# A constant of 4 bytes per partition becomes 64 bytes, and every buffer allocated behind it moves by 60 bytes

### What does this kernel compute?

```python
x = x + L0_ffn(L0_cond(x))   # routed low-rank product, 8 experts of rank 16
x = x + L1_ffn(L1_cond(x))   # quantized 1024x1024 product with outlier columns
x = x + L2_ffn(L2_cond(x))   # 1024x1024 base product + top-2 of 16 experts of rank 64
x = x + L3_ffn(L3_cond(x))   # relu(x up)^2 down + latent experts, then layer norm:

h = relu(einsum('bsh,hi->bsi', hidden_states, up_w)) ** 2
shared_out = einsum('bsi,ih->bsh', h, down_w)
...
return _layernorm(shared_out + routed_out, ln_gamma, ln_beta)   # (x-mu)*rsqrt(var+1e-5)*gamma+beta
```

### What was edited?

`eps`, which holds the 1e-5 of the layer norm, is 1 fp32 value per partition before and 16 values after. Its only reader takes the first of them. GpSimd fills it once with a memset. Everything allocated behind it starts 60 bytes later in each partition: 4 bytes past a multiple of 64 before, at a multiple after, but for layer 0's `l0_wa`, `l0_wb` and `taps0` (36 past before, 32 after).

```diff
@@ -1559,7 +1559,7 @@
-                act.activation(root[:, T:T + 1], ssq[:, T:T + 1], ACT.Sqrt, bias=eps[:], scale=1.0 / D).then_inc(rooted, 1)
+                act.activation(root[:, T:T + 1], ssq[:, T:T + 1], ACT.Sqrt, bias=eps[:, 0:1], scale=1.0 / D).then_inc(rooted, 1)
@@ -1821,7 +1821,7 @@
-        K["eps"] = s.sb("eps", [P, 1])
+        K["eps"] = s.sb("eps", [P, 16])
```

### What did one profiled run look like?

One profiled execution on the slowest core, in us unless ns is written; L12 is line 12 of the kernel. 1 busy time (PEld: TensorE's weight loads), 2 busy tenths in 40 slices (PEclk: granted clock), 3 DMA queues, 4 the chain that ended last, 5 costly groups with the idle time before them and its releaser, 6 DMA issues.

```text
span 1853.8 us, 22240 instructions
## 1 busy us (share of the span) xinstructions
PE 1741.4 (94%) x8396; PEld 1412.5 (76%) x8396; DVE 824.0 (44%) x1453; ACT 459.5 (25%) x694; POOL 340.2 (18%) x186
## 2 busy tenths in 40 slices
PE   7899847999799999999999999999999999999997
PEld 3578736878678888888668888888777888888876
DVE  4256578985524433443323333333272333333326
ACT  2344323433311111111132222221123222222212
POOL 1000011234223333333311111111201111111110
PEclk9899978999899999999999999999999999999999
DMA  8377323566533223332751111111292111111114
GB/s 308 95 193 191 114 71 124 180 194 220 207 97 117 93 95 106 117 93 83 200 178 56 46 46 45 45 45 46 98 333 69 46 46 46 45 45 45 46 57 159
DMA packets 126803, 205.80 MB, mean 111 GB/s; under 512 B 14436, under 2 KB 82092, under 8 KB 126124
## 3 DMA queue, kind: packets, MB, share of 16 engines
q1 hardware_dynamic: 109716, 158.41, 26.8%
q0 software_dynamic: 11264, 27.27, 4.6%
q10 hardware_dynamic: 5760, 19.27, 3.2%
HBM read 143.01 MB, written 61.89 MB: 111 GB/s over the span
## 4 chain that ended last, share of the span: by engine, by line
PE 72%; DVE 6%; DMA 5%; SPq 1%; issue 1%; ACT 1%; POOL 0%; DVEq 0%; ACTq 0%
PE pd L1410 24%; PE pu L1410 24%; PE l_po L1410 18%; PE pf L1410 2%; DMA scratch_x<-l_x 2%; PE l_py L1384 1%; PE l_pr L1368 1%; DVE row_peak L836 1%; DMA l_base_lo<-scratch_y_lo 1%; SPq L446 1%; DMA l_B_raw<-in_l_B 1%; DMA scratch_y_lo<-y_out_lo 1%; PE l_pc L1334 1%; DVE y1T L861 1%; ACT row_mag L791 1%
## 5 line engine op out<-in xcount | busy, mean ns | idle before, releaser
L1410 PE MATMUL pu<-l_base_hi,up_hi 128*128 128x512 f32 x640 | 253.4, 396 | 0.0
L1410 PE MATMUL pu<-l_base_lo,up_hi 128*128 128x512 f32 x640 | 252.9, 395 | 0.0
L1410 PE MATMUL pu<-l_base_hi,up_lo 128*128 128x512 f32 x640 | 252.9, 395 | 0.0
L1410 PE MATMUL pd<-down_hi,hid_hi 128*128 128x512 f32 x640 | 250.1, 391 | 2.9 <-issue 2.9
L1410 PE MATMUL pd<-down_hi,hid_lo 128*128 128x512 f32 x640 | 249.5, 390 | 0.0
L1410 PE MATMUL pd<-down_lo,hid_hi 128*128 128x512 f32 x640 | 249.5, 390 | 0.0
L1533 POOL TENSOR_TENSOR down_lo<-raw,down_hi 128x1024 fp32r<-128x1024 f32 x40 | 100.4, 2511 | 716.4 <-ACT down_hi L1546 716.4
L1698 DVE TENSOR_TENSOR hid_lo<-hidden,hid_hi 128x512 fp32r<-128x512 f32 x64 | 44.8, 701 | 406.4 <-ACT hid_hi L1607 406.4
L1638 DVE TENSOR_TENSOR acc<-pd,acc 128x512 f32<-128x512 f32 x224 | 144.0, 686 | 56.4 <-PE pd L1410 53.5
L1601 ACT ACTIVATE hidden<-pu 128x512 f32<-128x512 f32 x64 | 38.3, 598 | 474.5 <-PE pu L1410 474.5
L1410 PEld LDWEIGHTS pd<-down_hi,hid_hi 128*128 128x128 f32 x640 | 120.1, 188 | 29.7 <-issue 3.7
(11 more groups left out here) (244 smaller groups left out, 2850.9 us busy)
## 6 DMA issues: line engine op xcount, KB each, us to landing
X<-scratch_x SPq DMA_DIRECT2D x256, 64.0 KB, 2.7
l_x<-scratch_x SPq DMA_DIRECT2D x32, 512.0 KB, 4.8
raw<-in_up SPq DMA_DIRECT2D x32, 512.0 KB, 3.5
raw<-in_down SPq DMA_DIRECT2D x32, 512.0 KB, 4.2
x_in<-in_x SPq DMA_DIRECT2D x16, 512.0 KB, 4.2
scratch_x<-x_in SPq DMA_DIRECT2D x16, 512.0 KB, 3.3
scratch_x<-l_x SPq DMA_DIRECT2D x16, 512.0 KB, 5.1
scratch_y2T<-y2T SPq DMA_DIRECT2D x16, 512.0 KB, 3.0
```

Of the source, the lines that this page charges most:

```text
L1410: mm = pe.matmul(out, lhs[a], rhs[b], start=first and n == 0, stop=last and n == len(pairs) - 1)
```

### What were the times without the change?

| | |
|---|---|
| median of 3 runs | 1857.82 us (1857.61 to 1861.25) |
| profiled execution | 1855.62 us, its span 1853.8 us |
| granted TensorE clock, mean | 0.973 |
| PE busy | 1741.4 us (94%), 8396 instructions |
| PEld (weight loads, beside PE) | 1412.5 us (76%) |
| DVE, ACT, POOL busy | 824.0, 459.5, 340.2 us |
| share of PE in the chain that ended last | 72% (pd 24%, pu 24%, l_po 18%) |
| DMA | 205.80 MB, mean 111 GB/s |

### What happened to the run time?

New time over old: 0.9967, so close to no change.

Over 20 interleaved runs of each, the changed kernel takes 1849.84 us in the median (1844.96 to 1852.80), the kernel before 1856.11 us (1849.22 to 1861.25). The ratio is 0.9967, 95% interval 0.9958 to 0.9976: faster by 0.33%, about 6.3 us. The profiled execution took 1852.80 us, its span 1851.0 us. In layer 3, where the gain will turn out to lie, the granted clock was 1.00 before and after (stretches 960 to 1250 us and 1400 to 1700 us), so the clock isn't the cause.

The account below looks back on a forecast made before the run. The prediction took TensorE, busy 94% of the span, as the limit through the pitch of its fp32r products. Gains of 9.2 us (`pu`) and 2.5 us (layer 2) gave 1857.8 - 11.7 = 1846 us, range 1825 to 1871 us.

Parts of the forecast that it names:

- a faster pitch of the fp32r products at unchanged instructions: Layers 2 and 3, fp32r products back to back on TensorE: they run at shorter intervals, 11.7 us in all; faster given 0.60.
- how the two operands stand to each other, not in where each starts: fp32r products: unequal offsets of moving operand and weights cost time, 233.3 against 228.5 or 230.0 ns; no large gain from absolute alignment.
- the offsets differed by 4 bytes before the change: Products of l_base before the change: moving operand at a multiple of 64, weights 4 bytes past one, 233.3 ns each.
- A cost of unequal offsets, which the change makes equal everywhere: Products of l_base: their 233.3 ns come from offsets unlike those of their weights; the change removes this, 11.7 us in all.
- 9.2 us from all 1920 products `pu` at 4.8 ns: Layer 3, 3 x 640 products of l_base with up weights: each gets 4.8 ns shorter, 9.2 us on the path.
- 2.5 us from 768 products of l_base in layer 2: Layer 2, three groups of 256 products of l_base: each gets 3.3 ns shorter, 2.5 us on the path.
- l_B with crT, the other pair of layer 2, had equal offsets: Layer 2, products of l_B and crT: both 4 bytes off before the change, 230.0 ns each, 11.04 us for 48.
- plain fp32 products do not care: Plain fp32 passes on TensorE: about 430 ns each with both operands aligned or both off, so no gain there.
- A few us more from loads and stores at aligned places: Layer 1, loads and stores that begin on multiples of 64: may shorten it by a few us, held by the low end.
- The strongest rival: Products of down and B: an aligned moving operand itself costs 233.3 ns, adding 11.7 us, about 1870 us; slower given 0.20.
- the third reading: fp32r products: the region of memory, not the offset, sets the pitch, leaving 1858 us; within 0.2% given 0.20.

### Why was the prediction right, and which of its steps failed?

The main cause of the measured outcome is one distance. The change brought `up1`, the second of the two buffers of weights that layer 3 takes in turn (`up0`, `up1`), to a multiple of 256 bytes from `l_base`, the operand that streams past them, and 24 such products (`pu` in the profile) then take 5.45 us and not 5.60. That holds for 40 of the 80 pieces of 24 products in layer 3: 6.0 us, where 6.3 us were measured (1856.1 to 1849.8). The kernel before with nothing but 32 bytes of padding ahead of `up1` took 1850.6 us, against 1855.8 us without it in runs beside it.

The direction came out as forecast partly by luck. The forecast counted in multiples of 64, and by that a constant of 128 bytes, which keeps every large buffer at a multiple of 64, should have gained as much. It took 1854.3 us against 1855.8 (interval 0.9976 to 1.0006): the shift of 32 bytes happened to complete a multiple of 256 for one pair, and 64 bytes more undid it.

- **That the time would fall, by a faster pitch of the fp32r products at unchanged instructions:** right. 1846 us was forecast, 1849.84 us measured, inside 1825 to 1871 us. The forecast gain was 11.7 us, the measured one 6.3 us.
- **That the cost lies in how the two operands stand to each other, not in where each starts:** right in kind. With every large buffer 32 bytes past a multiple of 64 and the distances unchanged, layer 3 ran with the same pieces of 5.60 and 5.45 us, 900.2 us from its first product `pu` to the end against 900.1.
- **That the offsets differed by 4 bytes before the change:** wrong. The allocator rounds starts to 32 bytes; they differed by 32.
- **"A cost of unequal offsets, which the change makes equal everywhere":** this is the step that failed. It took the unit to be 64 bytes. With all operands at multiples of 64 and l_base 64 or 128 bytes off its weights modulo 256, the pieces still took 5.57 to 5.60 us; with the buffers 256 or 512 bytes apart those of layer 3 took 5.44. Modulo 256 the change equalled only the pair of l_base with up1, not l_base with up0 or with `y2s`, its weights in layer 2.
- **9.2 us from all 1920 products `pu` at 4.8 ns:** mis-sized both ways. Half of them gained, and by 6.2 ns each (233.3 to 227.1): 6.0 us.
- **2.5 us from 768 products of l_base in layer 2:** did not come, 5.60 us for 24 before and 5.60 to 5.61 after; their distance went from 32 to 64.
- **That l_B with crT, the other pair of layer 2, had equal offsets and so served as the reference for those 2.5 us:** wrong. The two lay 64 bytes short of a multiple of 256 and paid for it too, though less: 11.04 us for 48 products, and 10.95 to 10.98 at a multiple.
- **That plain fp32 products do not care:** right as far as seen, 429 to 430 ns a product of 512 columns for operands a multiple of 512 bytes apart and for a pair 160 bytes past a multiple of 256. The change itself moved neither pair's distance, so it was no test of this.
- **A few us more from loads and stores at aligned places, for the low end of the range:** no run shows this term. Layer 3 alone accounts for 6.0 of the 6.3 us.
- **The strongest rival, that an aligned moving operand costs 233.3 ns by itself and the change makes the kernel slower:** did not happen; l_base stayed at its place and half of its products in layer 3 turned fast. Nor does the region of memory set the pitch, the third reading: a move of `up1` by 32 bytes was enough.

The pitch of these products thus depends on how TensorE's own two operands stand to each other. The Trainium skill, in "TensorE: Matmul & The Clock Gate", section "Step-by-step: what each phase is for", has the engine read the streaming operand and the next weights through two independent ports, so that loading weights does not steal read bandwidth from the running product. The runs sit badly with that where the distance is no multiple of 256: 233.3 against 226.7 ns a product in layer 3, at a granted clock of 1.00, though which two reads meet was not isolated. By the Trainium skill, "SBUF — State Buffer", section "SBUF: two separate sides", TensorE never waits for another engine. Nothing here speaks against it, as the pitch follows the distance of TensorE's own operands, but no run tests it by itself.

### What carries over to other kernels?

Where fp32r products with new weights each time run back to back, try the weights and the moving operand a multiple of 256 bytes apart in the partition. In this kernel that was worth 21.6 us (1834.2 against 1855.8) for a few hundred bytes, and a multiple of 64 for each of them was not enough. Look at the lengths of equal pieces in the chain: two lengths for the same form of product (5.60 and 5.45 us for 24) show a cost that no wait shows. Before reasoning from offsets, take them from the built program, since the allocator rounds, and an innocent buffer of 4 bytes moves everything behind it by 32. And read such a change from the stage that it acts on: the kernel with all buffers 32 bytes further on had the same gain in layer 3 and none in the total (1856.1 us).

### What did the runs show of the hardware?

- In layer 3 the products `pu` (l_base with up0 or up1) had two levels: 5.44 us for 24 is 226.7 ns, which is 544 cycles at 2.4 GHz for 512 columns, and 5.60 us is 233.3 ns, 560 cycles (5.58 to 5.60 us were measured). The upper level was measured at 32, 64, 128 and 224 bytes modulo 256. There a wrong distance costs about 16 cycles a product.
- The cost isn't the same everywhere. The products of l_B with crT, 192 bytes modulo 256 apart, start 226, 229 and 232 ns apart in turn, 229.0 ns in the mean, for the whole piece of 48; at a multiple of 256 it is 226 to 227 ns after the first ten.
- The slow pitch is there with the first product of a slow piece, while the fast one can take a run-in. Where `pd` follows `pu`, the well placed products of down and hid start 224 to 236 ns apart for the first 3 to 10, and only then 226 to 227. That is so after pieces `pu` of 5.60 us, and in the changed kernel after those of 5.45 us with up1 as well (10 products there, 5 after those with up0). With distances of 256 and 512 throughout, this run-in is gone, and it is what `pd` gained (5.46 to 5.49 us down to 5.44). In those two kernels hid lies a multiple of 256 from l_base too; in the changed kernel it lies 64 bytes past one, and there the first load of hid starts at 1121.92 us, beside the last product `pu` of l_base at 1121.91. That fits loads of the next weights that meet the running stream, but it was not tried by itself.
- Why distances of 64 and 128 are hardly better than 32, why 192 costs less for l_B with crT than 224 for l_base with up1, and which two reads meet, stays open. That the load of the next weights meets the stream of the running product is the likeliest reading, but it was not isolated.
- Moving y1T and l_base to 32 past a multiple of 64 left layers 2 and 3 alone, yet the whole came to 1856.1 us and not 1850. Whether that place slows layers 0 and 1 stays open.
